# A graph layer's bias moved from TensorE to VectorE, a re-ordered tail, and GpSimd's gathers tied to VectorE's progress

### What does this kernel compute?

```python
deg_out = clip(segment_sum(ones, src), 1); deg_in = clip(segment_sum(ones, dst), 1)
h  = feats * rsqrt(deg_out)[:, None]
m  = segment_sum(h[src], dst) * rsqrt(deg_in)[:, None]
xx = (m @ W_gc + b_gc) + (feats @ W_res + b_res)
core = top-2 mixture of experts of xx (gelu FFN, 256 -> 512 -> 256)
y  = xx + core
z  = (y - mean(y, 0)) * rsqrt(var(y, 0) + 1e-5) * gamma + beta      # per feature, over the nodes
out = layernorm(feats + z, axis=-1)                                  # per node
```

### Which lines change?

**Bias.** TensorE's ninth matmul of each block goes, and with it `bias_r`, `minus_r` and the four VectorE instructions that prepared them; one VectorE instruction adds the two biases into `bias_s` (128 x 256). In stage 2 VectorE adds `bias_s` to the residual blocks in `res_buf`, for two blocks at once, in each pair ahead of the even block's `make_x` (`add_bias`); `make_x` now begins with a drain.

**Gathers.** Each of the 50 gathers of `dst_w` and `src_w` waits until `hist_ready` has reached 42 + k * 4 // 5 (k = 0 to 49, so 42 to 81; VectorE stands at 42 when `edge_ready` is raised and at 86 when it waits for the digits' inputs).

**Tail.** Group 0's results are loaded in two halves, and VectorE adds them and TensorE turns them by halves. ScalarE does `normalise(g)` in round g, not g - 1. VectorE does `invert(g - 1)` before the statistics of g, not after.

```diff
@@ -239,8 +239,7 @@
         pair_x = [pair_mem[:, s * 2 * D:(s + 1) * 2 * D].rearrange("p (b d) -> p b d", b=2) for s in range(2)]
         fblk = pair_mem[:, 0:D]
         bias_x = pair_mem[:, 2 * D:4 * D].rearrange("p (m d) -> p m d", m=2)
-        bias_r = sb("bias_r", [2, 2, D], F32R)
-        minus_r = sb("minus_r", [2, P], F32R)
+        bias_s = sb("bias_s", [P, D])
 
         res_mem = sb("res_mem", [P, 4 * D])
         res_buf = [res_mem[:, s * 2 * D:(s + 1) * 2 * D].rearrange("p (b d) -> p b d", b=2) for s in range(2)]
@@ -316,7 +315,7 @@
         deg_clipped, deg_root, rs_ready = sem("deg_clipped"), sem("deg_root"), sem("rs_ready")
 
         f_staged, fT_summed, fT_ready = sem("f_staged"), sem("fT_summed"), sem("fT_ready")
-        bias_ready, multiplied, prod_copied = sem("bias_ready"), sem("multiplied"), sem("prod_copied")
+        multiplied, prod_copied = sem("multiplied"), sem("prod_copied")
         res_out = [sem("res_out0"), sem("res_out1")]
         upper_ready, split = sem("upper_ready"), sem("split")
 
@@ -352,6 +351,7 @@
             sem("tx_done"), sem("tx_ready"), sem("w1_ready"), sem("h_done"), sem("h1_ready"), sem("tile_done"), sem("y_ready"))
 
         y_in, f_in = [sem(f"y_in{g}") for g in range(NFG + 1)], [sem(f"f_in{g}") for g in range(NFG + 1)]
+        y_half = sem("y_half")
         y_summed, y_turned, yT_copied = sem("y_summed"), sem("y_turned"), sem("yT_copied")
         var_ready, root_ready, scale_ready, scaled, z_turned, z_summed = (
             sem("var_ready"), sem("root_ready"), sem("scale_ready"), sem("scaled"), sem("z_turned"), sem("z_summed"))
@@ -538,7 +538,10 @@
                 sp.wait_ge(tiles_ready, 1)
                 sp.wait_ge(y_out[s], sent)
             pairs = ytab[0:2 * N, :].rearrange("(n k) d -> n (k d)", k=2)
-            for g in range(NFG + 1):
+            half = BPG // 2
+            sp.dma_start(results[0][:, 0:half].rearrange("p b k d -> p b (k d)"), blocks(pairs, 0, half)).then_inc(y_half, 16)
+            sp.dma_start(results[0][:, half:BPG].rearrange("p b k d -> p b (k d)"), blocks(pairs, half, half)).then_inc(y_in[0], 16)
+            for g in range(1, NFG + 1):
                 q, b = group(g)
                 sp.dma_start(results[g][0:q].rearrange("p b k d -> p b (k d)"), group_of(pairs, g)).then_inc(y_in[g], 16)
             for g in range(NFG + 1):
@@ -570,11 +573,18 @@
                 pool.indirect_dma_start(found[:, t, :], None, dstpad, bass.IndirectOffsetOnAxis(ap=row_w[:, t:t + 1], axis=0)
                                         ).then_inc(found_in[t // HALF], 16)
             pool.wait_ge(edge_ready, 1)
+
+            def paced(k):
+
+                pool.wait_ge(hist_ready, 2 * G_EDGE + k * 4 // 5)
+
             for t in range(NWT):
+                paced(t)
                 pool.indirect_dma_start(dst_w[:, t, :], None, dst_flat.rearrange("(n o) -> n o", o=1),
                                         bass.IndirectOffsetOnAxis(ap=edge_w[:, t:t + 1], axis=0)).then_inc(dst_w_in[t // HALF], 16)
             pool.wait_ge(pads_out[1], 16 * 3)
             for t in range(NWT):
+                paced(NWT + t)
                 pool.indirect_dma_start(src_w[:, t, :], None, src_flat.rearrange("(n o) -> n o", o=1),
                                         bass.IndirectOffsetOnAxis(ap=edge_w[:, t:t + 1], axis=0)).then_inc(src_w_in, 16)
 
@@ -885,9 +895,7 @@
                 nc.scalar.activation(inv[0:q, g % 2, 0:n], moments[0:q, g % 2, 0:n, 1], ACT.Sqrt, bias=eps_c[0:q, :]).then_inc(lnroot_ready, 1)
                 if g + 2 <= NFG:
                     scale_turned(g + 2)
-                if g > 0:
-                    normalise(g - 1)
-            normalise(NFG)
+                normalise(g)
 
 
         @block.tensor
@@ -934,9 +942,7 @@
                 pe.wait_ge(prod_copied, b + 1)
                 for m in range(2):
                     for k in range(K):
-                        last = pe.matmul(prod_ps[s][:, m * D:(m + 1) * D], fT[s][:, k, :], Wx_s[:, k, m, :], start=(k == 0), stop=(m == 0 and k == K - 1))
-                pe.wait_ge(bias_ready, 1)
-                last = pe.matmul(prod_ps[s][:, D:2 * D], minus_r[:, :], bias_r[:, 1, :], start=False, stop=True)
+                        last = pe.matmul(prod_ps[s][:, m * D:(m + 1) * D], fT[s][:, k, :], Wx_s[:, k, m, :], start=(k == 0), stop=(k == K - 1))
                 last.then_inc(multiplied, 1)
 
             def feats_step(b, s, pair=None):
@@ -1171,11 +1177,14 @@
 
             for g in range(NFG + 1):
                 rows, b = group(g)
-                pe.wait_ge(y_summed, g + 1)
+                if g > 0:
+                    pe.wait_ge(y_summed, g + 2)
                 if g >= 2:
                     pe.wait_ge(yT_copied, turns(g - 2))
                 for k in range(K):
                     for q, n in spans(g):
+                        if g == 0:
+                            pe.wait_ge(y_summed, q + 1)
                         for i in range(-(-n // P)):
                             m = pe.transpose(yT_ps[g % 2][k][q][:, i * P:i * P + rows], F[0:rows, b.start + q * (BPG // 2) + i, k * P:(k + 1) * P],
                                              ident[0:rows, 0:rows])
@@ -1279,14 +1288,7 @@
 
             count_pairs(0, 1)
             dve.wait_ge(weights_in, NW)
-            bias = bias_x[0:2, 0, :]
-            dve.tensor_tensor(bias, bias, bias_x[0:2, 1, :], ALU.add)
-            dve.tensor_scalar(minus_r[:, :], onesf[0:2, :], -1.0, None, ALU.mult)
-            dve.drain()
-            dve.tensor_copy(bias_r[:, 0, :], bias)
-            dve.drain()
-            dve.scalar_tensor_tensor(bias_r[:, 1, :], bias_r[:, 0, :].bitcast(F32), pcol[0:2, :], bias, ALU.mult, ALU.subtract)
-            dve.drain().then_inc(bias_ready, 1)
+            dve.tensor_tensor(bias_s[:, :], bias_x[:, 0, :], bias_x[:, 1, :], ALU.add)
             count_pairs(1, G_EDGE)
 
             dve.wait_ge(found_counted, 1)
@@ -1413,8 +1415,15 @@
                         for i in range(2):
                             one_hots(1, (j - (BPB - OHB)) * 2 + i)
 
+            def add_bias(s, nb, half):
+
+                dve.wait_ge(res_in[s], half * 16 + 16)
+                at = res_buf[s][:, 0:nb, :]
+                dve.tensor_tensor(at, at, bias_s[:, :].unsqueeze(1).to_broadcast([P, nb, D]), ALU.add)
+
             def make_x(n, j, s, h, half):
 
+                dve.drain()
                 dve.wait_ge(summed, n + 3)
                 dve.wait_ge(res_in[s], half * 16 + 16)
                 if not isinstance(j, int) or j >= 2:
@@ -1507,6 +1516,7 @@
                     choose(after, 1 - s, 2, P)
                 for i in range(6, 8):
                     one_hots(j * 2 + 1, i)
+                add_bias(s, 2, j // 2 if isinstance(j, int) else half)
                 for i in range(0, 2):
                     one_hots(j * 2 + 2, i)
                 make_x(j * 2, j, s, 0, j // 2 if isinstance(j, int) else half)
@@ -1532,6 +1542,7 @@
                 step(j, j % 2, None)
             make_x(NB - 2, NPAIR - 1, (NPAIR - 1) % 2, 1, (NPAIR - 1) // 2)
             choose(NPAIR - 1, (NPAIR - 1) % 2, 2, P)
+            add_bias(NPAIR % 2, 1, NPAIR // 2)
             make_x(NB - 1, NPAIR, NPAIR % 2, 0, NPAIR // 2)
             place(NPAIR - 1, (NPAIR - 1) % 2, 2)
             choose(NPAIR, NPAIR % 2, 1, TAIL)
@@ -1627,14 +1638,22 @@
                         dve.wait_ge(yT_copied, turns(g) - (K - k) * len(spans(g)) + q + 1)
                         dve.bn_stats(y_stats[:, k, 2 * g + q, :], yT[g][:, k, q * 512:q * 512 + n])
 
-            for g in range(NFG + 1):
+            def add_pairs(q, b, pair):
+
+                dve.tensor_tensor(F[0:q, b], F[0:q, b], pair[:, :, 0], ALU.add)
+                dve.drain()
+                dve.tensor_tensor(F[0:q, b], F[0:q, b], pair[:, :, 1], ALU.add).then_inc(y_summed, 1)
+
+            half = BPG // 2
+            dve.wait_ge(y_half, 16)
+            add_pairs(P, slice(0, half), results[0][:, 0:half])
+            dve.wait_ge(y_in[0], 16)
+            add_pairs(P, slice(half, BPG), results[0][:, half:BPG])
+            for g in range(1, NFG + 1):
                 q, b = group(g)
                 dve.wait_ge(y_in[g], 16)
-                dve.tensor_tensor(F[0:q, b], F[0:q, b], results[g][0:q, :, 0], ALU.add)
-                dve.drain()
-                dve.tensor_tensor(F[0:q, b], F[0:q, b], results[g][0:q, :, 1], ALU.add).then_inc(y_summed, 1)
-                if g > 0:
-                    count_turned(g - 1)
+                add_pairs(q, b, results[g][0:q])
+                count_turned(g - 1)
             count_turned(NFG)
             dve.drain()
             for k in range(K):
@@ -1666,11 +1685,11 @@
                 dve.wait_ge(f_in[g], 16)
                 dve.wait_ge(z_turned, g + 1)
                 dve.tensor_tensor(F[0:q, b], F[0:q, b], z_ps[g % 2][0:q, 0:n, :], ALU.add).then_inc(z_summed, 1)
+                if g > 0:
+                    invert(g - 1)
```

(2 more changed lines are left out.)

### What does the profiler show before the change?

How to read it: one execution, slowest core, us unless ns; L and a number is a source line. 1 busy time by engine, 2 the same in 40 slices (tenths; PEclk the granted TensorE clock), 3 DMA queues, 4 the chain that set the end, 5 groups by cost and what they waited for, 6 DMA issues and landing times.

```text
span 1713.5 us, 41901 instructions
## 1 busy us (share of the span) xinstructions
PE 1496.2 (87%) x11629; PEld 1250.3 (73%) x11630; DVE 1106.0 (65%) x2574; ACT 691.8 (40%) x1579; POOL 476.4 (28%) x442
## 2 busy tenths in 40 slices
PE   4964994999999999999999999599999999999342
PEld 3743773787777777777777877488888988888342
DVE  7952989787777777777777875344444444444585
ACT  1521757443434444344443433133333333333237
POOL 5357000012112112111121120555555555554000
PEclk9985997999999999999999999699999999999665
DMA  9112011010111011011011020787668757761754
GB/s 293 58 54 66 22 44 35 14 38 23 40 37 30 31 37 49 12 37 49 12 37 49 12 72 16 222 293 237 203 221 255 251 172 262 237 210 54 282 173 150
DMA packets 146046, 188.11 MB, mean 110 GB/s; under 512 B 16068, under 2 KB 114151, under 8 KB 145714
## 3 DMA queue, kind: packets, MB, share of 16 engines
q1 hardware_dynamic: 125986, 150.59, 26.9%
q0 software_dynamic: 18144, 35.99, 6.6%
q10 hardware_dynamic: 1872, 1.02, 0.2%
HBM read 141.42 MB, written 51.21 MB: 112 GB/s over the span
## 4 chain that ended last, share of the span: by engine, by line
PE 75%; DVE 7%; another core or an unknown queue 4%; issue 4%; ACT 4%; DVEq 3%; DMA 2%; POOL 0%; ACTq 0%; SPq 0%; POOLq 0%
PE banks L1031 31%; PE banks L1137 12%; PE banks L1146 11%; PE banks L1019 9%; PE banks L937 4%; PE banks L918 2%; DVE work L1233 1%; PE banks L1123 1%; PE banks L1050 1%; ACT big L875 1%; ACT counts_r L765 1%; DMA work<-ytab 1%; PE banks L928 1%; DVE big L1635 1%
## 5 line engine op out<-in xcount | busy, mean ns | idle before, releaser
L1031 PE MATMUL banks<-parts_r,counts_r 128*128 128x512 f32 x2401 | 609.2, 402 | 15.2 <-ACT counts_r L765 14.1
L1031 PEld LDWEIGHTS banks<-parts_r,counts_r 128*128 128x128 f32 x2401 | 436.9, 189 | 108.6 <-issue 23.6
L765 ACT CAST counts_r<-banks 128x784 fp32r<-128x784 f32 x392 | 301.9, 816 | 446.7 <-PE banks L1019 434.7
L1233 DVE TENSOR_TENSOR work<-edge,iota_two 128x1024 bf16<-128x1024 bf16 (+1 forms) x784 | 434.9, 625 | 58.2 <-PE banks L1019 46.5
L600 POOL DMA_INDIRECT lists<-entry,slot x98 | 117.6, 1200 | 795.7 <-DVEq L1485 720.2
L1137 PE MATMUL banks<-work 128*128 128x128 f32 x1984 | 252.1, 281 | 9.3 <-DVE work L1594 5.9
L1137 PEld LDWEIGHTS banks<-work 128*128 128x128 f32 x1984 | 233.4, 193 | 21.5 <-issue 13.3
L1146 PE MATMUL banks<-big,work 128*128 x992 | 234.7, 380 | 1.6 <-ACT work L835 1.6
L1594 DVE COPY work<-work 128x1024 f32 x125 | 91.9, 735 | 184.0 <-PE banks L1137 112.9
L1019 PEld LDWEIGHTS banks<-work 128*128 128x128 bf16 x3136 | 152.9, 99 | 72.3 <-issue 70.6
L1019 PE MATMUL banks<-work 128*128 128x98 bf16 x3136 | 185.0, 210 | 17.6 <-DVE work L1233 9.0
(11 more groups left out here) (212 smaller groups left out, 1143.1 us busy)
## 6 DMA issues: line engine op xcount, KB each, us to landing
work<-in_L_gnn_w_dram SPq DMA_DIRECT2D x64, 512.0 KB
big<-in_L_gnn_w_dram SPq DMA_DIRECT2D x64, 512.0 KB
ytab<-zeros SPq DMA_DIRECT2D x11, 1024.0 KB
big<-in_L_gnn_b_dram SPq DMA_DIRECT2D x64, 128.0 KB
restab<-big SPq DMA_DIRECT2D x7, 896.0 KB, 4.0
big<-xtab SPq DMA_DIRECT2D x7, 896.0 KB
res_mem<-restab SPq DMA_DIRECT2D x24, 256.0 KB, 2.8
xtab<-pair_mem SPq DMA_DIRECT2D x24, 256.0 KB, 2.2
```

The costliest lines, as they stand in the source:

```text
L765: nc.scalar.copy(counts[h][:, :, i * WB * WN:(i + 1) * WB * WN].rearrange("p b (h w) -> p h b w", h=2), built_ps[i % 2][:, :, 0:WB * WV // ...
L1031: last = pe.matmul(agg_ps[h], counts[h][:, b, :], parts[:, b, :], start=(b == 0), stop=(b == NB - 1))
L1233: return dve.tensor_tensor(hot, digits.rearrange("p (c t) -> p c t", t=2).unsqueeze(2).to_broadcast([P, c, n, 2]), iota_two[:, 0:n, :].uns ...
```

### How fast was the old version?

| | |
|---|---|
| median of 3 runs | 1735.58 us (1730.83 to 1735.68) |
| the profiled execution, its own time | 1715.37 us |
| its span, first to last instruction | 1713.5 us |
| TensorE | 1496.2 us busy, 87% of the span |
| VectorE | 1106.0 us, 65% |
| ScalarE | 691.8 us, 40% |
| GpSimd | 476.4 us, 28% |

### Faster or slower?

The kernel now needs 3.5% less time.

The kernel with the change takes 1672.08 us, the median of four runs (1667.67 to 1675.96). The one before took 1733.88 us in the four runs beside them (1730.83 to 1735.68). The ratio is 0.9654, with a 95% interval from 0.9621 to 0.9688: 61.8 us less, where 60.4 were predicted. The profiled execution took 1675.96 us, its span 1674.1. It is 39 us shorter than the profiled one of before, not 62. So its rows have to be read by stages, against the terms of the sum. Every ratio in this document compares only those executions of each kernel that are within 1.5% of its fastest, so where the kernel before spreads widely, a ratio near 1 means "as fast as before at its best".

The account below looks back on a forecast made before the run. Stage 1 was taken as held by VectorE's waits beside free-running gathers, elsewhere mostly TensorE's pace. Terms -49.3, -6.1, +1.0, 0, -6.0 sum to -60.4 us; from 1735.58, which carries over 20 us unexplained, that gives 1675 us, range 1652 to 1705.

Parts of the forecast that it names:

- Gathers, -49.3 us: Stage 1, second and third row of gathers: pacing shortens gathers to digits from 132.6 to 83.3 us.
- the lock: Stage 1: VectorE held up beside unpaced gathers, about 5.5 us at a time; 49.9 us in ten waits.
- Bias off TensorE, -6.1 us: Stage 1 without the ninth matmul: -3.9 us up to count 42, -1.3 preparation, -0.9 after the digits; between -3 and -8.
- from there on the gain is already in the 1.66 us above: Stage 1 after count 42: the ninth matmul's removal adds nothing beyond the 1.66 us per undisturbed count.
- Bias on VectorE, +1 us: Stage 2: 24 additions of 0.68 us and a drain below 0.1 fit in VectorE's 0.78 us wait before `make_x`.
- either way: Stage 2: TensorE's 14.1 us of waiting for ScalarE can shift in either direction with the phase of GpSimd's four sends.
- Tail, 0 and -6.0 us: Tail: halved load brings 0 us (-0.7 to +1.7); normalise in its own round brings -6.0 us (-3 to -7).
- 25 gathers in a row did nothing of the kind: First row of gathers: the earlier trace showed no stops of VectorE there, used against rivals 1 and 3; no size.
- rival 2: Stage 2: the bias addition is not covered and costs 18 us, giving 1692 us; chance 0.12.
- Rival 3: Paced gathers: each meeting costs a fixed 5.5 us wait, so the kernel gets slower, about 1910 us; chance 0.06.
- Rival 1: Paced gathers: the lock returns in small pieces costing 47 us, leaving -10 for the gathers, 1714 us; chance 0.13.
- Rival 4: Gathers: the pace does nothing until it bites, the lock sets in as before, +9, 1684 us; chance within forecast's 0.69.

Follow-up runs that it names:

- e9: The changed kernel with the first row of gathers paced too (all three rows), on the second set's chip: 1636.24 us, ratio 0.9818 to before.
- e4: The changed kernel plus a pace of one gather a count in the first row, on the first set's chip: 1635.75 us, ratio 0.9868 to before.
- f1: As f4, every row of gathers paced, but the tail's last loop in its old order: 1668.04 us, ratio 0.963 to before.
- f3: As f4, but rows two and three not paced, each of their gathers behind a memset without a drain: 1700.41 us, ratio 0.9812 to before.
- f4: The changed kernel with every row of gathers paced, base of the third set: 1655.22 us, ratio 0.9571 to before.
- third set: Runs f1 to f4 on a third chip, where the kernel before spread from 1722.3 to 1736.3 us (median 1733.2).
- f2: As f4, but the bias back on TensorE as a ninth matmul, without VectorE's addition and the drain: 1672.01 us, ratio 0.9657 to before.
- e3: The kernel before with only the new order of the tail's last loop, without the halved load: 1692.57 us, ratio 1.0199 to before.
- e6: The kernel before with a memset and a drain ahead of each gather of rows two and three, not tied to VectorE: 1759.14 us, ratio 1.0537.
- e1: The kernel before with only the second and third row of gathers paced: 1658.16 us, ratio 1.0007 to before.
- e2: The kernel before with only the bias moved to VectorE, gathers unpaced: median 1667.71 us (1639.48 to 1703.71), ratio 0.992 to before.
- first two sets: The follow-up runs named with e, on two other chips, where the kernel before spread from 1654.8 to 1708.9 us (median 1688).

### Why was the prediction right, point by point?

**Gathers, -49.3 us: right that the pace ends the lock, the size somewhat too large.** Where VectorE had next to no hold-up, the total holds closely: gathers to digits take 83.7 us in e9, 84.4 in e4, 86.7 in f1; predicted 83.3. Its parts don't, and that the total fits is partly luck. I had 73.0 us of counts and 10.3 behind them, for six gathers left and the last landing. In e9 the counts take 81.7 us and the digits wait 2.0 behind them for the last sources (3.4 in f1): undisturbed counts are 1.61 us, faster than my 1.66, but VectorE waits 8.7 us among them, nearly all for TensorE, and the gathers are through almost as soon as the counts. In the profile after the stretch took 94.0 us, 10.7 more than predicted. The sources were no limit there; VectorE's 20.1 us of waits were, 13.5 of them from 166 us on, where two gathers pass in a count of 3 us. That backlog was in the prediction (6 gathers left), but I had it run after the counts, free of cost to them. TensorE's clock has a part in it: it was granted 0.68 from 189.2 to 200 us, behind the last gather, where one block's product takes 3.76 us and the next, at full clock, 1.97, and VectorE still waited 2.0 us for it there. f3 against f4 puts the pace of rows two and three at 45.2 us in the third set, where before takes what it took in the first comparison. One thing is left out of that: f3 has a memset ahead of each gather, and no run has the two rows plainly unpaced beside f4.

What the prediction lacked is the engine that is held. It took the lock for gathers that stop VectorE. The traces show TensorE's matmuls coming late and VectorE waiting for them, and a pace that seldom holds a gather, but that runs out when VectorE stands.

**Bias off TensorE, -6.1 us: undersized.** f2 gives 9.4 us in stage 1. Up to the gathers 4.7 (predicted 5.2) and behind the digits 1.3 (0.9) are as predicted. The step that failed is "from there on the gain is already in the 1.66 us above": between gathers and digits f2 needs 3.4 us more than f1, and 2.3 of these are a longer wait of the digits for the last sources (5.75 us against 3.44).

**Bias on VectorE, +1 us: the sign was wrong, -1 to -5.3.** The addition's 0.68 us is exact and it is covered, as argued; the drain is 0.4 us and not below 0.1. What I had left as "either way" went one way: TensorE waits less for ScalarE. ScalarE's hold-ups in stage 2 are 12.6 us in 17 places in f2 and 10.3 in 15 before; with the bias on VectorE they are 9.2 in 12 in f1, 6.4 in 8 in f4, 5.6 in 7 after and 4.3 in 6 in f3. They too end with a semaphore of TensorE's (all 65 in these six profiles). It may be that with the addition in VectorE's queue GpSimd's sends fall at a bad moment less often; no run moved the sends alone, so that is not shown.

**Tail, 0 and -6.0 us: right.** First half -0.3, second half -6.2, by the path that was worked out: the last full normalise was to end 37.9 us after the first root, and ended 37.7 after.

**Start to gathers, a loss of 8.1 us in the profile, not foreseen.** The prediction leaned on the earlier trace rows for "25 gathers in a row did nothing of the kind". That was one lucky execution. In the profiles after, of e3 and of e6 VectorE has hold-ups in the unpaced first row, 14.4, 4.0 and 8.7 us in all, up to 7.6 each. It may also be why the two profiled executions are 39 us apart and the medians 62, since the one before had its first row free; no slower execution of before was profiled.

**The sum** came out within 3 us with its terms off in both directions, and that closeness is luck. Of the 61.8 us, 6.2 are the tail's and 14.7 the bias's by the third set; 41 are left for the pace of rows two and three (45.2 by f3 against f4), with the first row's hold-ups in either kernel. How much the pace brings depends on how far the kernel before is held up: on the chip of e1 it was 29.9 us in the median.

**The rivals.** The addition is covered, so rival 2 is out. Rival 3 is out: a count beneath a gather costs 1.62 us (as at 127 us). Rival 1 is half there: hold-ups come back in pieces (f4: 2.7, 5.6, 2.7 us). A standing VectorE announces nothing, so GpSimd's allowance runs out; the third of these ended that way, the first two while gathers still came 1.25 us apart. Rival 4 fails by f3: two rows without the pace cost 45 us.

**What stays open.** What a gather does to TensorE. Why one execution is held up and the next isn't (e2: 1639 to 1704 us with the same program), and why more so in the third set and the first comparison than in the first two sets. Also where the 20 us went that I carried over: the first row is one possible place, but no execution of before at 1735 us was profiled.

### What carries over to other kernels?

A long run of back-to-back indirect DMAs on GpSimd can hold up the other engines; tie its issue to the progress of the engine that matters, in every row and not in the worst one alone. When a wait has no known releaser, find in the kernel which semaphore it is for and who raises it: here both engines that stood were waiting for a third. When a kernel's time spreads by some per cent, remove the spread first, and only then take small parts away one by one: e3's time could not show the tail's 6 us, and f1's time showed it only roughly; their traces did. One profile is one execution; before resting a step on what did not happen in it, look at a second.

### What did the hardware show that was not expected?

- Beside gathers that come 1.25 us apart, TensorE's matmuls can come one by one with idle time that nothing known ends (19.5 us in before, 45.3 in f3, 0.3 in e9), and its semaphores rise late. VectorE and ScalarE stand for these semaphores, VectorE for up to 28.6 us at a stretch (f3). They go on 1.2 to 1.9 us after the last gather has ended (f3, f4), but also in the middle of a stream (141.24 in f3). With gathers 3.2 us apart and more there was no such wait (e6), and with one to a count of 1.61 us few.
- The Trainium skill (SBUF — State Buffer, "Who interferes with whom") puts contention between compute engines over SBUF down to the ports that VectorE and GpSimd share, held for a whole instruction, and says that TensorE and ScalarE never wait on anyone. The traces agree with it in part: a gather beneath an instruction with two SBUF inputs is stretched (1.31 us for 0.95). That instruction keeps its 1.22 us, and what is late is TensorE's, so the rule as it stands doesn't cover the hold-ups.
- The same stage differs between sets of runs, each on another chip: stage 2 takes 757 to 760 us in the first two and 770 to 777 in the third and in the first comparison. TensorE's wait for ScalarE, 9 to 16 us in the latter and 1.7 at most in the former, is the larger part of it.
- A memset and a drain ahead of an indirect DMA push it back by 2.2 us in the mean (e6); a memset alone is hidden in the 0.30 us between two gathers (f3).
